# Layer-2 lists of a routed FFN kernel: one list entry per partition, other batches, and other orders where the two layers meet

**Profiler page.** The page is one execution under the profiler, slowest core; times in us unless marked ns, Lnnn a source line. Parts: engine busy times, 40 slices in busy tenths (PEclk is TensorE's granted clock), DMA queues, the critical chain, the costliest instruction groups (busy, mean ns, idle before and its releaser), DMA issues. The chain is left out here.

```text
span 311.5 us, 6118 instructions
## 1 busy us (share of the span) xinstructions
PE 266.6 (86%) x1629; PEld 230.0 (74%) x1629; DVE 236.1 (76%) x726; ACT 149.6 (48%) x350; POOL 168.6 (54%) x173
## 2 busy tenths in 40 slices
PE   0568999999999999999599949859999999999910
PEld 0546787888888887888488839748999899999700
DVE  8686848779987998799838985888999986666600
ACT  4532433444444445435324433226666678888810
POOL 3659425443488638863672181427544427867760
PEclk9958999999999999999789995679999999999965
DMA  7562999611043114410333035259977756999830
GB/s 272 198 207 76 337 241 333 233 34 38 0 157 103 36 34 170 162 43 2 136 137 102 2 136 170 80 149 313 303 245 208 216 176 92 208 247 151 106 51 0
DMA packets 23280, 45.98 MB, mean 148 GB/s; under 512 B 4540, under 2 KB 8636, under 8 KB 22656
## 3 DMA queue, kind: packets, MB, share of 16 engines
q0 software_dynamic: 9488, 21.84, 25.9%
q1 hardware_dynamic: 13760, 23.74, 25.2%
HBM read 24.49 MB, written 25.80 MB: 161 GB/s over the span
## 5 line engine op out<-in xcount | busy, mean ns | idle before, releaser
L399 POOL DMA_INDIRECT out<-pair_out,dest_now x38 | 49.8, 1311 | 32.5 <-DVE pair_out L924 13.4
L475 ACT ACTIVATE aT_hi<-p_aT 128x512 fp32r<-128x512 f32 x19 | 11.4, 600 | 55.3 <-PE p_aT L1038 55.3
L1112 PE MATMUL p_y<-ctx_hi,aT_hi 128*128 x76 | 32.6, 429 | 0.3 <-ACT aT_hi L475 0.3
L1112 PE MATMUL p_h<-ctx_hi,xT_hi 128*128 x72 | 29.9, 416 | 1.4 <-ACT xT_hi L471 1.4
L350 POOL DMA_INDIRECT xin<-x,gather_row x19 | 20.3, 1070 | 19.7 <-DVE rec L725 15.6
L1113 PE MATMUL p_y<-ctx_lo,aT_hi 128*128 x76 | 30.9, 406 | 0.0
L372 POOL DMA_INDIRECT rows_a<-rec,dest x19 | 18.9, 996 | 21.8 <-DVE dest L799 17.1
L1113 PE MATMUL p_h<-ctx_lo,xT_hi 128*128 x72 | 28.4, 395 | 0.0
L357 POOL TENSOR_TENSOR rstd<-var_eps,neg_half 128x1 f32<-128x1 f32 x19 | 12.7, 670 | 26.8 <-DVE var_eps L694 24.0
L1058 PEld LDWEIGHTS p_rt<-route_w,x2T 128*128 128x128 f32 x152 | 20.5, 198 | 3.9 <-issue 2.5
L486 ACT ACTIVATE rec<-rec,neg_mean 128x512 f32<-128x512 f32 x19 | 13.7, 723 | 18.3 <-DVE var_eps L734 17.4
(11 more groups left out here) (254 smaller groups left out, 792.7 us busy)
## 6 DMA issues: line engine op xcount, KB each, us to landing
whole<-ctx_t SPq DMA_DIRECT2D x4, 1024.0 KB, 6.7
pair_x_late<-rows_b SPq DMA_DIRECT2D x14, 258.0 KB, 4.3
pair_x_early<-rows_a SPq DMA_DIRECT2D x12, 258.0 KB, 3.2
pair_x_late<-rows_a SPq DMA_DIRECT2D x10, 258.0 KB, 3.7
whole<-w_up SPq DMA_DIRECT2D x4, 576.0 KB, 6.3
rows_a<-pair_x_early SPq DMA_DIRECT2D x8, 258.0 KB, 11.8
rows_b<-pair_x_early SPq DMA_DIRECT2D x8, 258.0 KB, 12.6
pair_x_early<-rows_b SPq DMA_DIRECT2D x8, 258.0 KB, 3.2
```

Of the source, the lines that this page charges most:

```text
L399: nc.gpsimd.indirect_dma_start(out=out, out_offset=bass.IndirectOffsetOnAxis(ap=rows, axis=0), in_=pair_out[:, s % ORING, :], in_offset=No ...
L1112: nc.tensor.matmul(to, hi(i), w_hi(i), start=(i == 0), stop=False)
```

**Timings so far.**

| | us |
|---|---|
| median of 3 executions | 313.29 (312.49 to 316.4) |
| the profiled execution | 313.26 |
| its span in the profile | 311.5 |
| busy: TensorE | 266.6 (86%) |
| busy: VectorE | 236.1 (76%) |
| busy: GpSimd | 168.6 (54%) |
| busy: ScalarE | 149.6 (48%) |
| mean granted clock of TensorE | 0.925 of full |

**Computes.**

```
# 2048 tokens of 512; layer 1: each token has one of 4 experts, given by its id
h  = layernorm(x)
x1 = x + (silu(h @ W[e].T) * (h @ W[e].T)) @ W[e]        # W = ctx_2048, all three matrices the same
# layer 2: top 2 of 8 experts of width 64, with a rank-16 LoRA part
h2 = layernorm(x1)
scores = softmax(h2 @ G); value, index = top_k(scores, 2)
out = x1 + sum over the two experts e: value[e] * ((silu(h2 @ gate[e]) * (h2 @ up[e])) @ down[e] + (h2 @ A[e]) @ B[e])
```

**Change tried.** Nine edits go together:

- The batches become 4, 4, 5, 3, 3 tiles. The steps that are surely full after batches 2 and 3 are then 4 and 3: `EARLY` is 7 instead of 6. The record ring has 11 slots instead of 8, and `rec_runs` splits a batch where the ring wraps.
- The lists have one step per partition: `early_list` and the new `last_list` compare the ends of the experts with the partition's own number (`part_f`), sum over 7 experts, and TensorE turns the columns into rows (`turn_list`); `early_listed` and `last_listed` copy them to one partition. `taken` is brought up in `take`, later. The surplus per step goes to all partitions by a product with a diagonal (`spread_surplus`, `last_limits`).
- `early_list(0)` moves from the end of iteration 15 to iteration 17, between `lo_act` and `l1_gate`. `choose(15)` and `owners` of batch 3 move ahead of `l1_gate(18)`. `places`, `pair_gates` and `early_list(1)` of batch 3 move ahead of `residual(17)` and `lo_act(18)`.
- `places` comes ahead of `pair_gates`, and a scatter waits for the gates by a semaphore of its own.
- The logits are copied by ScalarE (`copy_logits`), not by VectorE.
- The inverse deviation of layer 2 is one `pow` per batch, not per tile.
- The onehot sum is over one batch (`held`), and TensorE adds the earlier ones up.
- Scatters of batch 2: five of phase a in iteration 17, five of phase b in iteration 18. At the change of layers `store(0)` goes ahead of the last batch's phase-a scatters, and its phase-b scatters go one behind each of the stores 2 to 4.
- At the change of layers TensorE, ScalarE and VectorE have other orders (below); tiles 17 and 18 are turned into the bank `p_aT`, and two of the early slots lie in freed input tiles.

```diff
-BATCHES = [(0, 4), (4, 8), (8, 12), (12, 15), (15, 19)]
+BATCHES = [(0, 4), (4, 8), (8, 13), (13, 16), (16, 19)]
...
+                step(nc.vector.tensor_copy(in_tiles[:, 0], count), do)
+                step(nc.vector.tensor_scalar(n_tiles[:, 0], in_tiles[:, 0], P.bit_length() - 1, None, ALU.logical_shift_right), do)
+                step(nc.vector.tensor_tensor(left[:, 0], n_tiles[:, 0], taken[:, 0, 0:NB], ALU.subtract), do)
+                nc.vector.scalar_tensor_tensor(rises[:, 0, 1], n_tiles[:, 0], -float(P), to_next[:, 0], ALU.mult, ALU.add)
+                step(nc.vector.tensor_tensor_scan(ends[:, 0], one_f[:, 0:NB], left[:, 0], 0.0, ALU.mult, ALU.add), do)
+                step(nc.vector.tensor_scalar(past[:, 0], ends[:, 0], part_f[:], None, ALU.is_le), do)
+                step(nc.vector.tensor_tensor(risen[:, 0, 0:2], past[:, 0].unsqueeze(1).broadcast_to([P, 2, NB]),
+                                             rises[:, 0, 0:2], ALU.mult), do)
+                step(nc.vector.tensor_reduce(at_step[:, 0, 0:2], risen[:, 0, 0:2], AX_X, ALU.add), do)
+                nc.vector.tensor_tensor(row_of[:, 0:1], at_step[:, 0, 1:2], row0[:, 0:1], ALU.add).then_inc(values_ready, 1)
...
+                if k == STEPS - 1:
+                    choose(k - 3)
+                    owners(LAST - 1)
+                if k == BATCHES[EARLY_BATCH[0]][1] + 4:
+                    early_list(0)
...
+            places(LAST - 1)
+            pair_gates(LAST - 1)
+            early_list(1)
             residual(STEPS - 2)
+            lo_act(STEPS - 1)
             statistics2(STEPS - 2)
-            lo_act(STEPS - 1)
-            places(last - 1)
             lo2(0)
-            early_list(1)
             choose(STEPS - 3)
             residual(STEPS - 1)
             statistics2(STEPS - 1)
+            early_listed(1)
             lo2(1)
             combine(0)
             gate_up(0)
+            lo2(2)
             choose(STEPS - 2)
-            lo2(2)
+            combine(1)
             al2(0)
+            gate_up(1)
             choose(STEPS - 1)
-            owners(last)
-            combine(1)
-            gate_up(1)
-            pair_gates(last)
+            owners(LAST)
+            lo2(3)
+            combine(2)
+            al2(1)
+            gate_up(2)
+            take(1)
+            lo2(4)
+            places(LAST)
             pair_finish(0)
-            places(last)
-            al2(1)
-            combine(2)
-            gate_up(2)
-            lo2(3)
-            whole_lists()
-            lo2(4)
-            for i in range(3, PAIRS + 2):
+            pair_gates(LAST)
+            pair_iteration(3)
+            last_list()
+            pair_iteration(4)
+            last_listed()
+            last_surplus()
+            pair_iteration(5)
+            last_limits()
+            for i in range(6, PAIRS + 2):
                 pair_iteration(i)
...
             turn_act(STEPS - 1)
             tx(0)
             l1_second(STEPS - 1)
-            turn_x2(STEPS - 2)
+            load_pair_expert(0)
+            turn_list(1)
             tx(1)
             pe.wait_ge(w2_lo_ready, PIECES)
             up(0)
+            turn_x2(STEPS - 2)
+            tx(2)
+            up(1)
             route(STEPS - 2)
             turn_x2(STEPS - 1)
-            tx(2)
+            tx(3)
             ta(0)
             route(STEPS - 1)
-            up(1)
+            up(2)
             down(0)
-            total(len(BATCHES) - 1)
-            rank(len(BATCHES) - 1)
             ta(1)
-            up(2)
-            tx(3)
             tx(4)
-            for i in range(3, PAIRS + 2):
+            up(3)
+            total(LAST)
+            rank(LAST)
...
+            up(5)
+            turn_list(2)
+            ta(4)
+            down(3)
+            tx(7)
+            up(6)
+            spread_surplus()
```

More of the change, by code:

```diff
@@ L178, in build @@
         slot, slot_lo, slot_hi = (scrap(1980 + TILES * i, TILES).bitcast(I32) for i in range(3))
[L182 to L185, removed]
+        region_row, limit = sb("region_row", [P, 2, NB + 1]), sb("limit", [P, 2, NB + 1])
+        in_tiles, n_tiles = sb("in_tiles", [P, 2, NB], I32), sb("n_tiles", [P, 2, NB], I32)
@@ L186, in build @@
+        left, ends, past, to_next = (sb(n, [P, 2, NB]) for n in ("left", "ends", "past", "to_next"))
         starts, taken = sb("starts", [P, NB]), sb("taken", [P, 2, E2])
         carry2 = sb("carry2", [P, 2, NB])
[L188 to L192, removed]
@@ L571, in _ @@
                 for b, (t0, t1) in enumerate(BATCHES):
-                    if k == t1 + 3:
+                    if k == min(t1 + 3, STEPS - 1) and b < LAST:
                         route_exp(b)
@@ L832, in early_list @@
-                nc.vector.tensor_scalar(ends[:, 0, :], ends[:, 0, :], float(n), None, ALU.min)
-                step(nc.vector.tensor_scalar(starts[:], starts[:], float(n), None, ALU.min), do)
-                step(nc.vector.tensor_tensor(left[:, 0, :], ends[:, 0, :], starts[:], ALU.subtract), do)
-                step(nc.vector.tensor_tensor(had[:, 0:NB], had[:, 0:NB], left[:, 0, :], ALU.add), do)
-            def whole_lists():
-                do = list_step
-                last = len(BATCHES) - 1
+                dve.wait_ge(total_ready, part + 1)
@@ new lines, in take @@
+            def take(part):
+                do = list_step
+                n = float(PARTS[part + 1] - PARTS[part])
+                step(nc.vector.tensor_tensor(starts[:], ends[:, 0], left[:, 0], ALU.subtract), do)
+                step(nc.vector.tensor_scalar(starts[:], starts[:], n, None, ALU.min), do)
+                step(nc.vector.scalar_tensor_tensor(starts[:], ends[:, 0], n, starts[:], ALU.min, ALU.subtract), do)
+                step(nc.vector.tensor_tensor(taken[:, 0, 0:NB], taken[:, 0, 0:NB], starts[:], ALU.add), do)
+                nc.vector.tensor_scalar(to_next[:, 0], taken[:, 0, 1:E2], float(P), float(CAP), ALU.mult, ALU.add)
+                step(nc.vector.tensor_scalar(row0[:, 0:1], taken[:, 0, 0:1], float(P), part_row[:], ALU.mult, ALU.add), do)
@@ L1079, in rank @@
                                  skip_group_check=True)
-                if b >= 1:
-                    nc.tensor.matmul(mine, ones[:], before[:, b - 1:b, :].broadcast_to([P, n, w]), start=False,
+                for u in range(b):
+                    nc.tensor.matmul(mine, ones[:], held[:, u:u + 1, :].broadcast_to([P, n, w]), start=False,
                                      stop=False, skip_group_check=True)
```

428 lines of the change are left out of this document (236 added, 192 removed).

**Effect.** Faster: a run takes 3.3% less time than it did.

The changed kernel takes 303.26 us (median of 4 executions, 303.07 to 304.11), against 313.39 (312.49 to 316.4, 4 executions) of the kernel before in the same comparison. The ratio is 0.9666, 95% interval 0.9599 to 0.9733: faster by 3.3%. The forecast was 303.3. Its profiled execution took 304.11 us, its span is 302.1 us against 311.5, so 9.4 us went.

A forecast was written before the change was run, and what follows sets the result against it. The bound was taken as TensorE's work plus two holes made by VectorE's in-order queue. 313.26 us less 10.0 (7.8 from the earlier last list, 2.2 from the seventh early step) gave 303.3; range 300 to 308.

The forecast's parts named there:

- if the clock is at half before 190: Sign that the prediction is wrong: TensorE's granted clock at half before 190 us.
- Up to mark 16: Layer-1 steps to step 15: 0.4 us saved VectorE work and 0.3 from later rank products; mark 16 at 145.55, from 146.25.
- 0.4 in all: Steps after batches 0 and 1: VectorE saves about 0.2 us, one PSUM copy, in each; bounds 0 and 1.5.
- Steps 16 and 17: Hole 1 disappears with a 1.6 us list moved later: marks 8.1 us apart each, mark 18 at 161.75, 6.5 gained.
- Last product: Last layer-1 product ends at 174.2 against 179.5, after TensorE waits of 0.85 for onehots and 0.6 for tile 17's residual.
- Last lists: Change of layers: VectorE needs 14.65 us from `owners`, lists ready at 196.5 against 204.3, 7.8 gained.
- The seventh step's 2.2 us: Layer 2: a seventh early step adds 2.2 us of gain; product of step 7 at 203.7 against 213.71.
- Behind step 7: 36 more steps, last stores and program end are the same work, so time saved at step 7's product stays saved.
- A: Rival, chance 0.16: loads of steps 4 to 6 come late behind batch 3's scatters, costing 2 to 3 us: 306.
- B: Rival, chance 0.14: the clock falls at the small waits of 0.85 and 0.6 us, costing about 3 us: 306.3.
- C: Rival, chance 0.03: clock stays low from rank of batch 3 to rank of batch 4, 13 us more: 316.
- D: Rival, chance 0.12: GpSimd's split meets nothing, waits overlap and lists are shorter: 301.

The follow-up runs named there:

- second profile: The changed kernel run again with no edit, as a yardstick beside other runs: 302.76 us (300.69 to 305.38, 6 executions).

**Why the prediction was right.**

The forecast of the end, 303.3, was met to 0.1 us. The causes it named are there: the first hole closed, `owners` came near 182, and the last list, short and early, set when step 7 could start. That the number fits so closely is partly luck, since errors of 1 to 2 us cancel. One of its own signs of being wrong came true: "if the clock is at half before 190". It fell at 189.0 in the first profile and at 187.4 in the second, right behind or within the wait of 2.8 us for step 3's gate, which the prediction had foreseen (2.9 us) and put "off this path". Up to the transpose of step 7 that was right: with the waits filled, that transpose came at the same time. Behind it, it wasn't.

**Up to mark 16: wrong by 1.25 us, in the kernel's favour.** Predicted 145.55, measured 144.30 (before, 146.25). The term that was mis-sized is the "0.4 in all", which counted VectorE's saved copy in the steps behind a batch: 1.68 came, a little outside its bound of 1.5. At the fourth mark 1.14 us were gained (51.17 to 50.03): 0.85 in the step that ends there, since the copy had stood behind a late input, a step that the prediction did not look at; the other 0.29 were there a step before, within the start's scatter. And 0.54 were gained in the step of 8.62 us, which lost a wait of 0.68 us before the centred tile's transpose (8.62 to 8.08; by which edit isn't shown). The moved rank was 0.3 as predicted.

**Steps 16 and 17: right.** 8.15 and 8.21 us, predicted 8.1 each. The list took 1.66 us, predicted 1.6. An instruction was held up beside GpSimd's again, as the earlier trace rows led it to expect: 1.23 us beside GpSimd's 1.27. It was `z_exp` of `pair_gates`, though, not the addition that ends `places` (0.17 us), and TensorE did not wait for it: the 0.3 us of waiting were not there. By the Trainium skill (SBUF — State Buffer, "Who interferes with whom") such an instruction and GpSimd's exclude each other; this trace agrees, with `z_exp` at 1.23 us here and 0.18 to 0.19 in the other four batches. "With its cover gone it would cost up to the 2.4 us": 1.68 measured in the run that put it back.

**Last product: right by a wrong wait.** Predicted 174.2, measured 173.17; the difference is the lead from mark 16. The 0.6 us wait for the residual was not there; 0.69 us went to the load of step 0 instead (0.16 in the second profile). The wait of 0.85 for the onehots was 0.58.

**`owners`: 182.0 predicted, 180.64 measured**; its own leg, from the last product, was 7.5 us, predicted 7.8.

**Last lists: 196.5 predicted, 194.37 measured.** From `owners` on the sum of 14.65 us was 13.73, the list itself 2.3 (2.0 predicted). So 9.9 us were gained here, not 7.8. "Lists to transposed rows 3.8" was 3.9.

**The seventh step's 2.2 us: the arithmetic came out, the reason did not.** The product of step 7 was predicted at 203.7 and came at 203.39. Two errors met there. The lists were 2.1 us ahead, and the leg from the transpose to the product of step 7 took 5.13 us, not 3.38, because TensorE ran at half clock until 206. The prediction had written down that half clock as an expected sign ("a half clock behind it") but took the leg from a trace where the clock came back sooner. What the seventh step is worth was not measured by itself: six steps with the lists 1.9 us earlier came out the same within 1 us, and seven steps with lists as early were 4.4 us ahead of them at step 11.

**Behind step 7: the same half clock once more.** "All is full, the time saved there is the time saved" missed 0.9 us: from that product to the last one it took 78.81 us before and 79.73 after (283.12 - 203.39). It lies in the step right behind: from the product of step 7 to that of step 8 it took 3.40 us (203.39 to 206.79), against 2.27 before (213.71 to 215.98).

**Rivals.** A (loads of steps 4 to 6 late) did not happen: the transpose of step 4 waited for nothing in either profile (181.64 and 181.57). In two variants step 5 waited 0.20 and 0.52 us for its load. B did not happen at the small waits in the two profiles of the changed kernel, nor at one of 3.29 us in a run that made it; but in the run with the short list at its old place the clock fell near 181.1 behind waits of 0.45 us and less, so B was a real risk. C: in the stretch it named the clock was 1.00 throughout. D (better, 301) did not come as written: GpSimd's split did meet an instruction, and the lists were not shorter (1.66 and 2.3 us, predicted 1.6 and 2.0). But TensorE waited neither for that instruction nor for the early lists, and the last list was ready 2.1 us sooner, which the slow leg took back.

**What to carry to other kernels.**

What an engine must give at a change of stages (here a list that lets the loads go) belongs ahead of work that fewer wait for (here the gate and sum of one more step), even where that engine isn't the one that looks busy: the same instructions in another order gave 3.4 us more. With two waits of 3 and 4 us the full work began at half clock; with one of 4.3 us it began at full clock, as the rest of the early steps ran in the slow time; so count an edit's legs at the clock that they will have, and count a step that one engine gains against what another does for it. A list of dependent small instructions cost just its length where the due result stood behind it (1.68 and 3.27 us), and nothing one step further on, where no TensorE wait follows it; at the change of layers 3.9 us more of it cost 1.8 at the end.

**What was not expected of the hardware.**

TensorE stood for 3.29 us in one run and its clock stayed at 2.4 GHz; it stood for 3.88 us at the same place in the kernel before, and the clock fell. In a third run it fell near 181.1 behind waits of 0.45 us and less. At the change of layers it fell at 189.0, behind a wait of 2.77 us, in the first profile and at 187.4, within one of 2.8 us, in the second. The same program came back to full clock at 206.0 or 204.5, and a variant with the same waits at 200.2; executions of one program differ by 1 to 2 us either way, which this may explain; that isn't shown, as only two of them have a profile. An edit of 1 us is only seen in legs of the profile, not in the medians.
